# Storing the equal-destination matrices of a four-layer graph network once and loading them in the later layers

### What does this kernel compute?

```python
x = _layernorm(x + _L0_gnn_ref(x, node_vec1, src, dst, edge_attr_4, edge_attr_64, ...))
x = _layernorm(x + _L1_gnn_ref(x, edge_index, edge_attr_4, edge_attr_16, ...))
x = _layernorm(x + _L2_gnn_ref(x, node_vec1, edge_attr_16, edge_attr_4, src, dst, ...))
x = _layernorm(x + _L3_gnn_ref(x, edge_attr_16, edge_attr_4, ..., edge_index))

# in each layer, L0 for example:
hid = silu(edge_scalars @ fc_w1 * _inv(R))
w = hid @ fc_w2 * _inv(FC_HID)
es, ev = h_s[edge_src], h_v[edge_src]
...                                    # products of w, es, ev and edge_attr
agg_s = jax.ops.segment_sum(mid_s, edge_dst, num_segments=n) * inv_nn
```

### What does the change do?

The edge pass of layer 0 compares all four tiles of a step in one operation and stores the result, 256 KB a step, in a table `same_dst`. The edge passes of layers 1 to 3 load their step's matrices from that table straight into `sel`, and have no comparison and no `drow`. TensorE then waits for the load where it waited for VectorE. The diff, cut to its core:

```diff
     def load_dst(self, sp, t, p):
+        reach(sp, self.sig["sel_made"], t - 1)
+        row = self.pr.d["dst_rows"][bass.ds(t, 1), :]
+        sp.dma_start(self.drow[p][:, :], row.to_broadcast([P, STEP + 2])).then_inc(self.sig[f"dst_loaded{p}"], 16)
+
+    def store_sel(self, sp, t, p):
+
+        reach(sp, self.sig["sel_made"], t + 1)
+        sp.dma_start(self.pr.same_dst[bass.ds(t * P, P), :], self.sel[p][:, :, :].rearrange("p j e -> p (j e)")).then_inc(
+            self.sig[f"sel_stored{p}"], 16)
+
+    def load_sel(self, sp, t, p):
         sig = self.sig
-        reach(sp, sig["sel_made"], t - 1)
+        reach(sp, sig["summed"], SUB * t - SUB)
         if self.chained:
-            reach(sp, sig["summed"], SUB * t - SUB)
-            sp.dma_start(self.cont[p][0:1, :], ...).then_inc(sig[f"dst_loaded{p}"], 16)
-        row = self.pr.d["dst_rows"][bass.ds(t, 1), :]
-        sp.dma_start(self.drow[p][:, :], row.to_broadcast([P, STEP + 2])).then_inc(sig[f"dst_loaded{p}"], 16)
+            sp.dma_start(self.cont[p][0:1, :], self.pr.cont_rows[bass.ds(t, 1), :]).then_inc(sig[f"sel_loaded{p}"], 16)
+        sp.dma_start(self.sel[p][:, :, :].rearrange("p j e -> p (j e)"), self.pr.same_dst[bass.ds(t * P, P), :]).then_inc(
+            sig[f"sel_loaded{p}"], 16)
...
     def make_sel(self, dve, t, p):
-        reach(dve, sig[f"dst_loaded{p}"], dma_count(t, p, 32 if self.chained else 16))
+        reach(dve, sig[f"dst_loaded{p}"], dma_count(t, p, 16))
+        reach(dve, sig[f"sel_stored{p}"], dma_count(t - 2, p, 16))
         reach(dve, sig["summed"], SUB * t - SUB)
-        for j in range(SUB):
-            ins = dve.tensor_scalar(self.sel[p][:, j, :], self.drow[p][:, 1 + j * P:1 + (j + 1) * P],
-                                    pr.dst_f[:, bass.ds(t * SUB + j, 1)], None, ALU.is_equal)
-        ins.then_inc(sig["sel_made"], 1)
+        dve.tensor_tensor(self.sel[p][:, :, :], self.drow[p][:, 1:1 + STEP].rearrange("p (j e) -> p j e", j=SUB),
+                          pr.dst_f[:, bass.ds(t * SUB, SUB)].unsqueeze(2).to_broadcast([P, SUB, P]), ALU.is_equal).then_inc(
+            sig["sel_made"], 1)
...
 # edges_conv, SyncE (layer 0 has compares=True, layer 2 False)
-            rolled(sp, T, [(load_index, 0), (load, 1), (load_dst, 2), (store, 5)], 4)
+            if compares:
+                rolled(sp, T, [(load_index, 0), (load, 1), (load_dst, 2), (store_sel, 3), (store, 5)], 4)
+            else:
+                rolled(sp, T, [(load_index, 0), (load, 1), (load_sel, 3), (store, 5)], 4)
 # edges_conv, TensorE, before the sums of a step
-                reach(pe, sig["sel_made"], t)
+                if compares:
+                    reach(pe, sig["sel_made"], t)
+                else:
+                    ec.sel_loaded(pe, t - 1, 1 - p)
 # layer 1, SyncE: (load_dst, 1) -> (load_sel, 2); layer 3, SyncE: (load_dst, 4) -> (load_sel, 5)
 # layers 1 to 3, VectorE: make_sel is gone
```

More of the change, by code:

```diff
@@ L331, with __init__ @@
 class EdgeCommon:
-    def __init__(self, pr, ctx, sig, tables, sums, rows_read, row_width=D, banks=2, chained=False):
+    def __init__(self, pr, ctx, sig, tables, sums, rows_read, row_width=D, banks=2, chained=False, compares=False):
         nc = pr.nc
@@ L346, in __init__ @@
         self.rows_in = [[sb(f"e_g{k}_{p}", [P, SUB, row_width]) for p in range(2)] for k in range(len(tables))]
-        self.drow = [sb(f"e_drow{p}", [P, STEP + 2], I32) for p in range(2)]
+        if compares:
+            self.drow = [sb(f"e_drow{p}", [P, STEP + 2], I32) for p in range(2)]
         self.sel = [sb(f"e_sel{p}", [P, SUB, P]) for p in range(2)]
@@ L362, in load_dst, with sel_loaded @@
     def load_dst(self, sp, t, p):
+        reach(sp, self.sig["sel_made"], t - 1)
[6 more added lines that the diff above has]
+    def load_sel(self, sp, t, p):
         sig = self.sig
-        reach(sp, sig["sel_made"], t - 1)
+        reach(sp, sig["summed"], SUB * t - SUB)
         if self.chained:
-            reach(sp, sig["summed"], SUB * t - SUB)
-            sp.dma_start(self.cont[p][0:1, :], self.pr.cont_rows[bass.ds(t, 1), :]).then_inc(sig[f"dst_loaded{p}"], 16)
-        row = self.pr.d["dst_rows"][bass.ds(t, 1), :]
-        sp.dma_start(self.drow[p][:, :], row.to_broadcast([P, STEP + 2])).then_inc(sig[f"dst_loaded{p}"], 16)
+            sp.dma_start(self.cont[p][0:1, :], self.pr.cont_rows[bass.ds(t, 1), :]).then_inc(sig[f"sel_loaded{p}"], 16)
+        sp.dma_start(self.sel[p][:, :, :].rearrange("p j e -> p (j e)"), self.pr.same_dst[bass.ds(t * P, P), :]).then_inc(
+            sig[f"sel_loaded{p}"], 16)
+    def sel_loaded(self, pe, t, p):
+        reach(pe, self.sig[f"sel_loaded{p}"], dma_count(t, p, 32 if self.chained else 16))
     def gather(self, pool, t, p4):
@@ L581, in grouped, with edges_conv @@
             (0, c + NS, v, vector_factor), (NV, c + NS, x, cross_factor), (NS, c + 96, m[0:NS, :], scalar_factor)]
-def edges_conv(pr, name, into, fc1, fc2, hidden_in, edge_features, cross, s_parts, v_map, v_factors, n_s, s_columns, v_col):
+def edges_conv(pr, name, into, fc1, fc2, hidden_in, edge_features, cross, s_parts, v_map, v_factors, n_s, s_columns, v_col,
+               compares):
     nc, T, pr.name = pr.nc, pr.T, name
@@ L596, in edges_conv @@
         width = v_col + 3 * NV
-        ec = EdgeCommon(pr, ctx, sig, [(pr.table_a, 0)], into, "messages", D + 2 * NV, banks=1)
+        ec = EdgeCommon(pr, ctx, sig, [(pr.table_a, 0)], into, "messages", D + 2 * NV, banks=1, compares=compares)
         tp = TensorProduct(pr, ctx, sig, cross, "tp")
@@ L631, in load @@
                 sp.dma_start(feat[p][0:hidden_in, :], edge_features[:, bass.ds(t * STEP, STEP)]).then_inc(sig[f"feat_loaded{p}"], 16)
-            rolled(sp, T, [(lambda t, p: ec.load_index(sp, t, p), 0), (lambda t, p: load(t, p % 2), 1),
-                           (lambda t, p: ec.load_dst(sp, t, p % 2), 2), (lambda t, p: ec.store(sp, t, p % 2), 5)], 4)
+            if compares:
+                rolled(sp, T, [(lambda t, p: ec.load_index(sp, t, p), 0), (lambda t, p: load(t, p % 2), 1),
+                               (lambda t, p: ec.load_dst(sp, t, p % 2), 2), (lambda t, p: ec.store_sel(sp, t, p % 2), 3),
+                               (lambda t, p: ec.store(sp, t, p % 2), 5)], 4)
+                for p in range(2):
+                    sp.wait_ge(sig[f"sel_stored{p}"], 16 * (T // 2))
+            else:
+                rolled(sp, T, [(lambda t, p: ec.load_index(sp, t, p), 0), (lambda t, p: load(t, p % 2), 1),
+                               (lambda t, p: ec.load_sel(sp, t, p % 2), 3), (lambda t, p: ec.store(sp, t, p % 2), 5)], 4)
             ec.load_firsts(sp)
@@ L766, in combine @@
             def combine(t, p):
-                ec.make_sel(dve, t, p)
+                if compares:
+                    ec.make_sel(dve, t, p)
                 reach(dve, sig["scalars_taken"], t + 1)
@@ L822, in _ @@
             rolled(sp, T, [(lambda t, p: ec.load_index(sp, t, p), 0), (lambda t, p: load(t, p % 2), 1),
-                           (lambda t, p: ec.load_dst(sp, t, p % 2), 1), (lambda t, p: ec.store(sp, t, p % 2), 4)], 4)
+                           (lambda t, p: ec.load_sel(sp, t, p % 2), 2), (lambda t, p: ec.store(sp, t, p % 2), 4)], 4)
             ec.load_firsts(sp)
@@ L1726, in _ @@
             rolled(sp, T, [(lambda t, p: ec.load_index(sp, t, p), 0), (lambda t, p: load(t, p % 2), 1),
-                           (lambda t, p: load_mask(t, p % 2), 3), (lambda t, p: ec.load_dst(sp, t, p % 2), 4),
+                           (lambda t, p: load_mask(t, p % 2), 3), (lambda t, p: ec.load_sel(sp, t, p % 2), 5),
                            (lambda t, p: ec.store(sp, t, p % 2), 7)], 4)
@@ L1997, in hand_down @@
                 ins.then_inc(sig["handed"], 1)
-            rolled(dve, T, [(lambda t, p: ec.make_sel(dve, t, p), 4), (subtract_top, 4), (softmax_values, 3),
+            rolled(dve, T, [(subtract_top, 4), (softmax_values, 3),
                             (weigh, 4), (maxima, 3), (hand_down, 4), (first_product, 1)])
@@ L2014, in build @@
         pr.mask_rows = nc.dram_tensor("mask_rows", (T, STEP + 1), F32, kind="Internal").ap()
+        pr.same_dst = nc.dram_tensor("same_dst", (T * P, STEP), F32, kind="Internal").ap()
         pr.first = nc.dram_tensor("first", (n, 1), I32, kind="Internal").ap()
@@ L2032, in build @@
                    [(0, 0, l2s[0:NS, :], k_s), (NS, 0, l2s[NS:96, :], k_s * r3)],
-                   l2v, (k_v, k_v, k_v * r2), 96, [(0, 96, 0)], 96)
+                   l2v, (k_v, k_v, k_v * r2), 96, [(0, 96, 0)], 96, True)
         nodes_layer0(pr)
@@ L2042, in build @@
                     (NS, 1, ws[NS:96, :], k_m * r3)],
-                   wv, (k_m, k_m, 0.0), NS + 1, [(0, 1, 0), (1, NS, 2)], NS + 2)
+                   wv, (k_m, k_m, 0.0), NS + 1, [(0, 1, 0), (1, NS, 2)], NS + 2, False)
         nodes_layer2(pr)
```

### What did one profiled run look like?

One profiled execution on the slowest core, in us unless ns is written; L12 is line 12 of the kernel. 1 busy time (PEld: TensorE's weight loads), 2 busy tenths in 40 slices (PEclk: granted clock), 3 DMA queues, 4 the chain that ended last, 5 costly groups with the idle time before them and its releaser, 6 DMA issues. The chain is left out here.

```text
span 7542.8 us, 148009 instructions
## 1 busy us (share of the span) xinstructions
PE 5546.8 (74%) x35088; PEld 5052.1 (67%) x35088; DVE 5334.5 (71%) x19238; ACT 3737.7 (50%) x9415; POOL 3997.5 (53%) x4011
## 2 busy tenths in 40 slices
PE   3449999544588777777999466658888888887777
PEld 3337888444488667776888455557777777776776
DVE  1117888699777644544777566659999999996666
ACT  0004555588655456665555599943333333333444
POOL 6765555576566554444556455544444444443665
PEclk6559999755699989999999788878888888887665
DMA  6764455588655455554555577732222222222555
GB/s 127 119 114 128 140 141 142 154 234 232 181 163 161 130 144 151 149 152 123 150 148 150 142 221 223 222 102 66 68 68 68 69 69 66 68 68 75 162 161 153
DMA packets 811668, 1019.31 MB, mean 135 GB/s; under 512 B 232759, under 2 KB 517048, under 8 KB 811470
## 3 DMA queue, kind: packets, MB, share of 16 engines
q1 hardware_dynamic: 614062, 688.53, 32.2%
q0 software_dynamic: 183424, 297.90, 16.7%
q10 hardware_dynamic: 14112, 32.12, 1.4%
HBM read 623.47 MB, written 394.59 MB: 135 GB/s over the span
## 5 line engine op out<-in xcount | busy, mean ns | idle before, releaser
L494 POOL DMA_INDIRECT n_s_rows<-sums,n_s_idx x1568 | 1566.0, 999 | 1159.4 <-DMA n_s_idx<-first 750.2
L381 POOL DMA_INDIRECT l_e_g<-table_a,l_e_gidx x1176 | 1211.3, 1030 | 1511.0 <-DVE l_rows L1915 585.1
L1849 ACT ACTIVATE l_turned<-l_turn_ps 128x384 f32<-128x384 f32 x784 | 371.3, 490 | 932.7 <-PE l_turn_ps L1768 926.2
L429 ACT ACTIVATE l_e_out<-l_e_sums 128x192 f32<-128x192 f32 (+3 forms) x1568 | 488.1, 311 | 331.9 <-PE l_e_sums L421 137.8
L681 PEld LDWEIGHTS l_m_ps<-l_w,l_turned 128*128 128x128 f32 x3920 | 521.5, 191 | 57.8 <-ACT l_turned L729 55.1
L681 PE MATMUL l_m_ps<-l_w,l_turned 128*128 128x96 f32 (+2 forms) x3920 | 553.3, 272 | 5.6
L1768 PE MATMUL l_turn_ps<-ident,l_tp_msg 128*128 128x128 f32 x2352 | 433.6, 310 | 133.5 <-DVE l_tp_msg L547 111.9
L729 ACT ACTIVATE l_turned<-l_turn_ps 128x384 f32<-128x384 f32 (+1 forms) x784 | 321.7, 435 | 408.4 <-PE l_turn_ps L674 408.3
L381 POOL DMA_INDIRECT l_e_g<-table_x,l_e_gidx x392 | 389.6, 994 | 190.2 <-issue 110.9
L1101 PE MATMUL n_acc_a<-n_w,n_xa 128*128 128x160 f32 x784 | 227.8, 467 | 331.2 <-DMA n_xb<-in_xT_narrow 326.9
L381 POOL DMA_INDIRECT l_e_g<-table_c,l_e_gidx x392 | 400.3, 1021 | 129.4 <-issue 129.4
(11 more groups left out here) (264 smaller groups left out, 18188.7 us busy)
## 6 DMA issues: line engine op xcount, KB each, us to landing
l_e_drow<-in_dst_rows SPq DMA_DIRECT2D x392, 257.0 KB, 3.7
table_x<-n_x SPq DMA_DIRECT2D x196, 320.0 KB
n_x<-table_x SPq DMA_DIRECT2D x196, 320.0 KB, 4.1
table_a<-n_f SPq DMA_DIRECT2D x196, 320.0 KB
sums<-l_e_out SPq DMA_DIRECT2D x98, 384.0 KB, 4.5
sums<-l_e_out SPq DMA_DIRECT2D x98, 328.0 KB
sums<-l_e_out SPq DMA_DIRECT2D x98, 324.0 KB, 4.2
table_a<-p_h ACTq DMA_DIRECT2D x98, 320.0 KB
```

Source lines behind the costliest of these rows:

```text
L381: pool.indirect_dma_start(out=self.rows_in[k][p][:, j, 0:D], out_offset=None, in_=table, in_offset=bass.IndirectOffsetOnAxis(ap=self.gathe ...
L429: act.activation(self.out[p][:, j, 0:self.width], self.o_ps[k % 2][:, 0:self.width], ACT.Copy).then_inc(self.sig["out_ready"], 1)
L494: pool.indirect_dma_start(out=self.rows[p][:, j, :], out_offset=None, in_=self.sums, in_offset=bass.IndirectOffsetOnAxis(ap=self.idx[p][:, ...
L1849: act.activation(turned[k % 2][:, :], turn_ps[k % 2][:, 0:3 * P], ACT.Copy).then_inc(sig["turn_taken"], 1)
```

### How fast was the old version?

| | |
|---|---|
| time, median of three runs | 7538.3 us (7520.71 to 7543.33) |
| the profiled execution, its span | 7544.61 us, 7542.8 us |
| busy: PE, PEld, DVE, ACT, POOL | 74%, 67%, 71%, 50%, 53% |
| layer 0 edges, 700 to 1200 us: PE, DVE busy; clock; DMA share | 499.80 us, 416.97 us; 1.00; 0.50 |
| layer 1 edges, 2200 to 2600 us: PE, DVE busy; clock; DMA share | 337.24 us, 309.25 us; 1.00; 0.57 |
| layer 2 edges, 3700 to 4000 us: PE, DVE busy; clock; DMA share | 297.44 us, 226.74 us; 1.00; 0.53 |
| layer 3 edges, 5300 to 6700 us: PE, DVE busy; clock; DMA share | 1131.20 us, 1327.81 us; 0.89; 0.24 |
| slices 8 to 10 of the page (nodes of layer 0): PE busy, clock, in tenths | 5 4 4, 7 5 5 |
| a VectorE operation over 128x512 (line 311) | 692 ns |

### Did it help?

The edit cost 9.8% of the run time.

The changed kernel takes 8266.8 us, median of four runs (8263.02 to 8281.11), against 7538.1 us (7520.71 to 7543.33) before: a ratio of 1.0977 with a 95% interval of 1.0957 to 1.0997, so 729 us slower. The profiled execution took 8281.11 us, its span is 8279.3 us.

A forecast was written before the change was run, and what follows sets the result against it. It took layer 0 as bound by TensorE, layer 3 by VectorE. Loop 635 us plus clock 60 minus removed comparisons 70 gave 625 us more, so 8165 us, range 8050 to 8330 us.

The forecast's parts named there:

- The mechanism: Layer 0: everything behind the new store moves back one step; 1.3 us slack becomes about 6.6 us wait.
- The step at full clock: Layer 0: one step takes 14.4 us with the single wide comparison, where it took 7.92 us.
- The landing of the features: Layer 0: the features land 4.5 us after their issue by SyncE, part of the closed loop.
- The clock: Layer 0: TensorE idles almost half the time, so matmuls on the loop run slower; some 60 us allowed.
- the loop: Layer 0: hidden product, weights, messages, comparison, queue, landing; 6.5 us a step more, 635 us over 98 steps.
- The gains of the removed comparisons: Layers 1 to 3: 40 us gained in layer 3, 30 in layer 1, nothing in layer 2; 70 us subtracted.

### Why was the prediction right, and which of its terms were mis-sized?

The main cause: in layer 0 the new store of the matrices waits, in SyncE's in-order queue, for a comparison one step younger than the one which that queue waited for before, and the feature loads stand behind it. With that store one step later in the order and nothing else changed the kernel took 7520.0 us instead of 8266.8 us. With the wait alone put into the kernel before, and nothing stored, it took 8215.5 us instead of 7538.3 us. With the features moved ahead of the wait it took 7516.5 us.

- **The mechanism.** The prediction said that everything behind the store moves back by a whole step, that the features' slack of 1.3 us becomes a wait of 6.6 us, and that layer 0 then runs as a loop of hidden product, weights, messages, comparison, queue and landing. The trace shows that loop: between 700 and 2000 us TensorE's hidden product, the first thing in its step, is held by the features' landing in 81 of 81 steps, 5.6 us each where 6.6 were forecast (the shorter landing, below, is most of the difference), and a step went from 7.92 to 15.63 us. The Trainium skill's page "DMA: Bandwidth & Descriptors" (section "Anatomy of one DMA — SWDGE (gpsimd) path") has any semaphore wait done by the issuing sequencer before it dispatches. The trace agrees for SyncE: it starts no transfer between 999.12 and 1012.19 us, and four, one after the other, within 2.3 us of the comparison's end at 1012.02 us.
- **The step at full clock** was forecast at 14.4 us. With TensorE kept busy, so that its clock stayed at 1.00, it measured 13.68 us: some 8.0 us from the product's start to the comparison's end, as forecast, 1.9 to 2.3 us in the queue, where 1.85 us were forecast, and the landing.
- **The landing of the features** is the term that was too long: 4.5 us were taken over from the kernel before, and it is 3.6 us. The slower pace is not the reason. With the features moved ahead of the wait TensorE was full, 175 GB/s were moved and they landed in 3.5 us; with the store one step later, at the same 175 GB/s, they took 4.4 us. What goes with it is the order: in the two kernels with 4.4 and 4.5 us the load of the destinations, 257 KB, is issued at the head of the group that the features end, in the others behind the features. No run changed that order alone.
- **The clock** was allowed 60 us, a figure that was not worked out from any price of a matmul, and is worth 179 us or more, by the run with products added in the wait (8088.3 instead of 8266.8 us; a step is 1.95 us shorter, which over 98 steps would be 191 us). The granted clock of layer 0 fell from 1.00, the level of 2.4 GHz, to a mean of 0.78 between its two levels. The products right after the wait of some 5.5 us pay it, hidden product and weights, 2.05 and up to 3.19 us instead of 1.08 and 1.68; the sums later in the step take 0.49 us as before. Those two products are on the loop, so what they lose counts in full: from the hidden product's start to the comparison's end it is 10.47 us in a step of the changed kernel, and 8.05 us with the products added. The Trainium skill's "TensorE: Matmul & The Clock Gate" (What's actually happening) tells of a gate with two rates, set by how busy the engine has lately been. The run with added products agrees: products that compute nothing of use brought 1.00 back.
- **The gains of the removed comparisons** were counted as 70 us and are about 18 us: the kernel with the store one step later is 0.23% faster (0.13 to 0.33) than the kernel before, and its layer 0 is as long as before. In layer 3 the prediction let half of 85 us come back as a longer wait of VectorE for TensorE; by the traces some 70 us came back, as the layer's sums take only 14 us less. That wait grew from 42.8 to 79.7 us in 1200 us, by estimate some 57 us over the layer's 1844 us. In layer 1, 30 us were estimated and 5 came. There the trace shows GpSimd's gathers filling the step: over 530 us they are busy 357 us before and 361 us after, their own issuing and the wait for indices take another 140 and 163 us, and their wait for VectorE could only fall from 33 to 6 us. Layer 2, counted at nothing, gave nothing: its sums take 626 us in both kernels. The reasons for layers 1 and 3 are read from traces and were not tried apart.

Summed: the loop about 70 us shorter than forecast, the clock some 120 to 130 us dearer, the gains some 50 us smaller, which leads from the forecast 625 us to about 730; measured were 729 us. The direction and the mechanism held, and three sizes did not. They partly cancelled, so that the forecast 8165 us came within 102 us of the measured time is in part luck.

### What carries over to other kernels?

In an in-order issue queue, a new transfer can cost more by what its wait does to the transfers behind it than by its bytes: here 677 us went with the wait alone, and nothing that shows with the bytes. Write down for each entry which step of which engine it waits for, and whether something behind it feeds that same engine earlier in the loop. Here the lag of one entry in SyncE's loop, 3 or 4, decided between 8267 and 7520 us with the same bytes moved. Once TensorE has begun to wait, look at its clock as well: here it fell from 1.00 to 0.78, and the loop, which runs through the first products after the wait, paid 179 us or more for it.

### What did the runs show of the hardware?

Adding 24 useless products a step to TensorE in layer 0 made the changed kernel 179 us faster, by holding its clock at 1.00 instead of 0.78. With the store of the matrices one step later, 256 KB more a step at full pace, 175 GB/s against 141, left the features' landing where it was (4.4 us against 4.5) and TensorE full. With the load of the destinations issued behind the features instead of at the head of their group, and again 175 GB/s, they landed in 3.5 us. The wide comparison of 128x512 took 0.68 us where four of 128x128 took 0.86 us together.
